# Decay exponents of a Mamba-style mixer: across-tile blocks from broadcast rows and a bias, own-tile blocks in two PSUM banks, output weights scaled in place

**Profiler page.** One profiled execution on the slowest core, in us unless ns is written; L12 is line 12 of the kernel. 1 busy time (PEld: TensorE's weight loads), 2 busy tenths in 40 slices (PEclk: granted clock), 3 DMA queues, 4 the chain that ended last, 5 costly groups with the idle time before them and its releaser, 6 DMA issues.

```text
span 663.9 us, 10987 instructions
## 1 busy us (share of the span) xinstructions
PE 609.0 (92%) x3485; PEld 430.1 (65%) x3485; DVE 453.4 (68%) x766; ACT 394.9 (59%) x532; POOL 432.0 (65%) x373
## 2 busy tenths in 40 slices
PE   3987999999998999999998999999999999989986
PEld 1655567855786567855676557865677567757655
DVE  6796985299724985289734985289735985287845
ACT  4876655666565655666566655766566654752422
POOL 4264899459971799548981799548982899514401
PEclk9998999999998999999999999999999999999979
DMA  8320201020000201020010201020010102900001
GB/s 276 98 64 2 76 3 43 0 75 5 8 37 3 77 3 42 1 74 5 1 43 3 77 3 42 0 75 4 2 43 2 34 3 50 207 5 1 1 0 64
DMA packets 13704, 25.81 MB, mean 39 GB/s; under 512 B 6276, under 2 KB 9732, under 8 KB 13264
## 3 DMA queue, kind: packets, MB, share of 16 engines
q1 hardware_dynamic: 13360, 23.77, 12.8%
q10 hardware_dynamic: 288, 1.31, 0.5%
HBM read 22.21 MB, written 2.03 MB: 37 GB/s over the span
## 4 chain that ended last, share of the span: by engine, by line
POOL 30%; issue 29%; PE 26%; DVE 10%; ACT 2%; DMA 1%; POOLq 1%; SPq 0%; DVEq 0%; ACTq 0%
PE proj L480 10%; POOL y_all L1497 9%; POOL conv L1471 8%; PE misc L571 7%; POOL sq_half L1505 5%; POOL w_lo L1485 4%; DVE conv L1059 2%; PE proj L605 2%; POOL rstd L1513 1%; DMA conv<-xT 1%; POOL sq_sum L1508 1%; POOL wo_nw L1460 1%; PE misc L552 1%; DVE mix_all L1161 1%; DVE mix_all L1088 1%
## 5 line engine op out<-in xcount | busy, mean ns | idle before, releaser
L1471 POOL TENSOR_TENSOR conv<-conv,shifted 128x506 f32<-128x506 f32 x96 | 160.3, 1672 | 121.2 <-DVE conv L1059 120.9
L1088 DVE TENSOR_TENSOR mix_all<-mix_all,score 128x768 f32<-128x768 f32 x112 | 122.5, 1094 | 55.3 <-ACT mix_all L915 55.0
L480 PE MATMUL proj<-x_hi,w_hi 128*128 128x512 f32 x264 | 117.1, 443 | 14.6 <-DVE conv L1059 12.5
L915 ACT ACTIVATE mix_all<-lmat 128x768 f32<-128x768 f32 x112 | 90.3, 807 | 45.3 <-PE lmat L523 45.2
L1059 DVE SCALAR_TENSOR_TENSOR conv<-proj,taps,conv 128x510 f32<-128x510 f32 (+1 forms) x152 | 112.7, 742 | 2.7
L571 PE MATMUL misc<-wo_nw,y_all 128*128 128x256 f32 x448 | 104.4, 383 | 3.9 <-DVE score L1079 3.9
L480 PE MATMUL proj<-x_hi,w_lo 128*128 128x512 f32 x264 | 104.8, 397 | 0.0
L480 PE MATMUL proj<-x_lo,w_hi 128*128 128x512 f32 x264 | 104.1, 394 | 0.0
L871 ACT ACTIVATE conv<-proj,taps 128x512 f32<-128x512 f32 x76 | 58.9, 775 | 69.7 <-PE proj L480 69.5
L571 PEld LDWEIGHTS misc<-wo_nw,y_all 128*128 128x128 f32 x448 | 83.4, 190 | 20.8 <-DVE score L1079 7.1
L1497 POOL TENSOR_TENSOR y_all<-y_all,gate 128x256 f32<-128x256 f32 x112 | 96.0, 864 | 0.0
(11 more groups left out here) (217 smaller groups left out, 991.1 us busy)
## 6 DMA issues: line engine op xcount, KB each, us to landing
w_raw<-w_in SPq DMA_DIRECT2D x14, 640.0 KB, 4.4
wo_raw<-w_out SPq DMA_DIRECT2D x8, 512.0 KB, 4.4
conv<-w_v SPq DMA_DIRECT2D x4, 512.0 KB, 8.4
w_raw<-w_o SPq DMA_DIRECT2D x4, 512.0 KB, 15.9
w_raw<-w_in ACTq DMA_DIRECT2D x2, 640.0 KB, 7.1
conv<-xT SPq DMA_DIRECT2D x2, 512.0 KB, 7.4
acc<-x_rows SPq DMA_DIRECT2D x1, 1024.0 KB, 7.2
cs_l<-cs_l_dram SPq DMA_DIRECT2D x64, 9.0 KB
```

The lines of the kernel that those rows point to most:

```text
L480: mm = pe.matmul(unit_bank(n, u), lhsT=w[:, j, k, :], rhs=x[:, k, half * HALF:(half + 1) * HALF], start=(i == 0), stop=(i == len(parts) - 1))
L915: act.activation(mix_all[:, q % MIXES, :], pair, ACT.Exp, scale=-1.0).then_inc(exp_done, 1)
L1088: dve.tensor_tensor(mix[q % MIXES][:, :, :, :], mix[q % MIXES][:, :, :, :], score[b % 2][:, :].rearrange("p (c l) -> p c l", c=3).unsqueez ...
L1471: pool.tensor_tensor(dst, dst, src, ALU.add).then_inc(conv_done, 1)
```

**Timings so far.**

| what | value |
|---|---|
| time, median of 3 runs (lowest to highest) | 662.29 us (661.92 to 664.61) |
| profiled execution: time / span | 665.68 us / 663.9 us |
| TensorE, VectorE, ScalarE, GpSimd busy | 92%, 68%, 59%, 65% |
| one group in the loop, first GpSimd convolution add to the next group's | 214.89 to 288.67 us |
| ScalarE: exponential 128x768, mean | 807 ns, 112 records |
| ScalarE: SiLU 128x512 from PSUM / 128x1024 | 596 ns / 1055 ns |
| ScalarE: first tap 128x512, scale and bias from columns | 775 ns |
| GpSimd: scaling of the output weights, at 198.77 us | 1.90 us, after 3.26 us idle |
| DMA traffic in all / share of the 16 engines by the kernel's main queue | 25.81 MB / 12.8% |

**Computes.**

```python
dt   = softplus(dt + dt_bias);  Abar = dt * -exp(A_log);  cs = cumsum(Abar, -1)   # per head
# L[l, s] = exp(cs[l] - cs[s]) for s <= l, else 0   (per sequence and head, 256 x 256)
# S[l, s] = C[l] . B[s]                            (per sequence and group)
Y = (S * L) @ (x * dt) + D * x
g = Y * silu(gate);  g = g * rsqrt(mean(g*g over the group) + eps) * norm_weight
out = g @ W_out;     x1 = layernorm(x + out)
```

**Patch.** The own-tile blocks keep the TensorE differences, now 2 x 256 columns in one PSUM bank, the two banks taken in turn, so that a pair waits for the exponential of the pair before the last one. The across block gets no matmul: its 128 x 128 exponent per head is formed by ScalarE from a broadcast row (the target's cumulative sum, loaded to all partitions by DMA, 512 KB for a sequence and group) and a bias column (the source's cumulative sum, transposed once). `wo_raw` is gone: the output weights are loaded into `wo_nw` at the end of the group before and GpSimd scales them in place at the group's step q = 2.

```diff
 def differences(g, q):
-    banks = pair_banks()
     if p == 0: pe.wait_ge(cs_loaded[b % 2], ...)
-    if q >= 1 or not isinstance(g, int) or g >= 1:
-        pe.wait_ge(exp_done, QS * g + q)
-    pe.matmul(banks[:, 0:2 * SEQ], lhsT=s_rows[:, p, 0, :], rhs=l_rows[:, p, 0:2, :, :] ...)
-    pe.matmul(banks[:, 2 * SEQ:2 * BLK], lhsT=s_rows[:, p, 1, :], rhs=l_rows[:, p, 2, :, :] ...).then_inc(l_ready, 1)
+    if q == 0 and not (isinstance(g, int) and g == 0):
+        pe.wait_ge(exp_done, QS * g)
+    if q >= 2:
+        pe.wait_ge(exp_done, QS * g + q - 1)
+    for c in range(2):
+        mm = pe.matmul(pair_bank(q)[:, c * SEQ:(c + 1) * SEQ], lhsT=s_rows[:, p, c, :],
+                       rhs=l_rows[:, p, c, :, :] ..., start=True, stop=True)
+    mm.then_inc(l_ready, 1)

-def exponential(g, q):
-    act.wait_ge(l_ready, QS * g + q + 1)
-    act.wait_ge(y_ready, QS * g + (q + 1 if q else MIXES))
-    act.activation(mix_all[:, q % MIXES, :], pair, ACT.Exp, scale=-1.0).then_inc(exp_done, 1)
+def exponential(g, q, mix_free):
+    if p == 0: act.wait_ge(across_loaded[b % 2], 16 * (2 * g + b // 2 + 1))
+    act.wait_ge(y_ready, mix_free)
+    for i in range(2):
+        act.activation(mix[q % MIXES][:, 1, i, :], across[b % 2][:, 2 * p + i, :], ACT.Exp,
+                       bias=cs_tok[:, b % 2, h], scale=-1.0)
+    act.wait_ge(l_ready, QS * g + q + 1)
+    act.activation(mix[q % MIXES][:, 0:3:2, :, :], pair_bank(q)..., ACT.Exp, scale=-1.0).then_inc(exp_done, 1)

 # SyncE
+def load_across(g, b):
+    sp.dma_start(across[b % 2]..., cs_x_dram[b, h, :]...partition_broadcast(P)).then_inc(across_loaded[b % 2], 16)
 def turn_cs(b):
-    sp.wait_ge(l_ready, QS * g + PAIRS * (b + 1))
+    sp.wait_ge(exp_done, QS * g + PAIRS * (b + 1))
     load_cs(...)
+    load_across(...)
-    sp.wait_ge(wo_scaled, g + 1); sp.dma_start(wo_raw[:, :, :], w_out[g + 1]).then_inc(wo_loaded, 16)   # after gated
+    # at the end of the step
+    sp.wait_ge(misc_ready, misc_no(g, "oa", BATCH - 1) + 1)
+    sp.dma_start(wo_nw[:, :, :], w_out[g + 1]).then_inc(wo_loaded, 16)

 # GpSimd
-    pool.wait_ge(misc_ready, misc_no(g, "oa", BATCH - 1) + 1)      # end of the group
-    scale_out_weights(g + 1, 1 - k, turn + k)
+    if q == 2:
+        scale_out_weights(g, k, turn)                              # wo_nw <- wo_nw * norm weights
```

More of the change, by code:

```diff
@@ L79 @@
 ROWS = HEAD_ROW[1] + 2 * NPART
+CS_STORES = 8
+CS1_STEPS = 10
 MISC = ([("x0", 0), ("x1", 0), ("s", 0)]
@@ L98 @@
 IN_SBUF, ON_ACT = ROOTS[0][1], ROOTS[1][1]
-SQ_STEPS, MAX_STEPS, DT_STEPS, SIM_STEPS, CS_STEPS = 3, 4, 5, 8, 24
+SQ_STEPS, MAX_STEPS, DT_STEPS, SIM_STEPS, CS_STEPS = 3, 4, 5, 8, 19
 V_SEQ, V_NORM, V_EXP, V_ROUTE = 2, 3, 17, 21
@@ L120, in sem @@
             return ctx.enter_context(nc.semaphore(name))
-        cs_l_dram = nc.dram_tensor("cs_l_dram", (BATCH, NPART, 2, HEADS // 2, BLK), BF16, kind="Internal").ap()
+        cs_l_dram = nc.dram_tensor("cs_l_dram", (BATCH, NPART, 2, HEADS // 2, SEQ), BF16, kind="Internal").ap()
         cs_s_dram = nc.dram_tensor("cs_s_dram", (BATCH, NPART, HEADS, SEQ), BF16, kind="Internal").ap()
+        cs_x_dram = nc.dram_tensor("cs_x_dram", (BATCH, HEADS, P), F32, kind="Internal").ap()
         x_hi = sb("x_hi", [P, KT, TOK], F32R)
@@ L134, in bass_mixer_moe_kernel @@
         xdt = [sb(f"xdt{k}", [P, 2, GCH]) for k in range(2)]
-        cs_l = [sb(f"cs_l{k}", [ROWS, PAIRS, 3, 2, P], BF16) for k in range(2)]
+        cs_l = [sb(f"cs_l{k}", [ROWS, PAIRS, 2, 2, P], BF16) for k in range(2)]
         cs_s = [sb(f"cs_s{k}", [ROWS, PAIRS, 2, P], BF16) for k in range(2)]
+        across = [sb(f"across{k}", [P, HG, P]) for k in range(2)]
+        cs_tok = sb("cs_tok", [P, 2, 2 * HEADS])
         mix_all = sb("mix_all", [P, MIXES, 2 * BLK])
@@ L145, in bass_mixer_moe_kernel @@
         sq_sum = [sb(f"sq_sum{k}", [P, SEQ]) for k in range(2)]
-        wo_raw = sb("wo_raw", [P, XT, DM])
         wo_nw = sb("wo_nw", [P, XT, DM])
@@ L184, in bass_mixer_moe_kernel @@
         cs2 = head_rows(5, 2 * P)
-        rest2 = conv[1][:, 5 * HALF + 2 * P:5 * HALF + 4 * P]
-        part_l = y_all[:, :, :].rearrange("h k c -> h (k c)")[:, 0:2 * NPART * BLK // 2] \
+        part_l = y_all[:, :, :].rearrange("h k c -> h (k c)")[:, 0:2 * NPART * SEQ // 2] \
             .bitcast(BF16).rearrange("h (b k l) -> h b k l", b=2, k=NPART)
@@ L219, in bass_mixer_moe_kernel @@
         cs_stored = sem("cs_stored")
+        across_loaded = [sem("across_loaded0"), sem("across_loaded1")]
+        cs_tok_set = sem("cs_tok_set")
         cs_loaded = [sem("cs_loaded0"), sem("cs_loaded1")]
@@ L307, in unit_bank, with pair_bank @@
             return lmat[:, u - 2 * SPLIT_T, :] if 2 * SPLIT_T <= u < CONV_U else proj[:, u % 2, :]
-        def pair_banks():
-            return lmat[:, :, :].rearrange("p a c -> p (a c)")[:, 0:2 * BLK]
+        def pair_bank(q):
+            return lmat[:, q % 2, :]
         def x1_bank(b):
@@ L347, in _ @@
             sp.dma_start(dnw[0][:, :, :], d_norm[0]).then_inc(dnw_loaded[0], 16)
-            sp.dma_start(wo_raw[:, :, :], w_out[0]).then_inc(wo_loaded, 16)
+            sp.dma_start(wo_nw[:, :, :], w_out[0]).then_inc(wo_loaded, 16)
             sp.dma_start(acc[:, :, :], x_rows).then_inc(acc_loaded, 16)
@@ L371, in _ @@
                              neg_s[r0:r0 + HEADS, :, :, :]).then_inc(cs_stored, 16)
-            sp.wait_ge(cs_stored, 6 * 16)
+                sp.dma_start(cs_x_dram[b0:b0 + 2, :, :].rearrange("b h l -> h b l"),
+                             cs2[r0:r0 + HEADS, :].rearrange("h (b l) -> h b l", b=2)).then_inc(cs_stored, 16)
+            sp.wait_ge(cs_stored, CS_STORES * 16)
             sp.wait_ge(rows_copied, 2 * 16)
-            cs_l_rows = cs_l_dram.rearrange("b k i p (c l) -> b i k (p c) l", c=3)
+            cs_l_rows = cs_l_dram.rearrange("b k i p (c l) -> b i k (p c) l", c=2)
             cs_s_rows = cs_s_dram.rearrange("b k (p i) (c l) -> b i k p c l", i=2, c=2)
             def load_cs(g, b):
-                p, n = PAIRS * g, 3 * PAIRS
+                p, n = PAIRS * g, 2 * PAIRS
                 pc = slice(n * g, n * g + n) if isinstance(g, int) else bass.ds(n * g, n)
@@ L387, in load_cs @@
                         .then_inc(cs_loaded[b % 2], 16)
-            load_cs(0, 0)
-            load_cs(0, 1)
+            def load_across(g, b):
+                h = slice(HG * g, HG * g + HG) if isinstance(g, int) else bass.ds(HG * g, HG)
+                sp.dma_start(across[b % 2][:, :, :].rearrange("p h l -> p (h l)"),
+                             cs_x_dram[b, h, :].rearrange("h l -> (h l)").partition_broadcast(P)) \
+                    .then_inc(across_loaded[b % 2], 16)
+            for b in range(2):
+                load_cs(0, b)
+                load_across(0, b)
             def step(g, k, weights, next_group):
@@ L395, in turn_cs @@
                     if b < 2 or next_group:
-                        sp.wait_ge(l_ready, QS * g + PAIRS * (b + 1))
+                        sp.wait_ge(exp_done, QS * g + PAIRS * (b + 1))
                         if b < 2:
                             load_cs(g, b + 2)
+                            load_across(g, b + 2)
                         else:
                             load_cs(g + 1, b - 2)
+                            load_across(g + 1, b - 2)
                 turn_cs(0)
@@ L410, in step @@
                     sp.dma_start(dnw[1 - k][:, :, :], d_norm[g + 1]).then_inc(dnw_loaded[1 - k], 16)
-                    sp.wait_ge(wo_scaled, g + 1)
-                    sp.dma_start(wo_raw[:, :, :], w_out[g + 1]).then_inc(wo_loaded, 16)
                 for b in range(1, BATCH):
@@ L417, in step @@
                         load_weights(g + 2, 1)
+                if next_group:
+                    sp.wait_ge(misc_ready, misc_no(g, "oa", BATCH - 1) + 1)
+                    sp.dma_start(wo_nw[:, :, :], w_out[g + 1]).then_inc(wo_loaded, 16)
             with sp.Fori(0, (GROUPS - 2) // 2) as i:
@@ L517, in differences @@
                     pe.wait_ge(cs_loaded[b % 2], 64 * (2 * g + b // 2 + 1))
-                if q >= 1 or not isinstance(g, int) or g >= 1:
-                    pe.wait_ge(exp_done, QS * g + q)
+                if q == 0 and not (isinstance(g, int) and g == 0):
+                    pe.wait_ge(exp_done, QS * g)
+                if q >= 2:
+                    pe.wait_ge(exp_done, QS * g + q - 1)
                 l_rows, s_rows = cs_l[b % 2], cs_s[b % 2]
[L521 to L525, removed]
+                for c in range(2):
+                    mm = pe.matmul(pair_bank(q)[:, c * SEQ:(c + 1) * SEQ], lhsT=s_rows[:, p, c, :],
+                                   rhs=l_rows[:, p, c, :, :].rearrange("r i l -> r (i l)"), start=True, stop=True)
+                mm.then_inc(l_ready, 1)
             def mixed(g, q):
@@ L575, in project_out @@
                     mm.then_inc(misc_ready, 1)
[L577 to L588, removed]
             def last_out_rows(g, b, t):
@@ L708, in last_step @@
                     if q >= 1:
```

(55 more changed lines are left out.)

**Forecast.** TensorE is 92% busy, but in the pair steps VectorE (5.93 of 6 us) and GpSimd (6.00 of 6) were taken as full beside it. Sum: 662.3 - 3 - 2 + 9 - 2 = 664.3 us; predicted 664, range 652 to 673.

**Outcome.** Slower: a run takes 4.0% more time than it did.

The changed kernel takes 689.87 us (688.73 to 692.31, 4 runs) where the kernel before took 662.24 us: a ratio of 1.0395, 95% interval 1.0361 to 1.0428, so 27.6 us slower. Its profiled execution has a span of 687.5 us, against 663.9; the profiled execution of the kernel before took 665.68 us, over its median, so the spans differ by 23.6 us only.

A forecast was written before the change was run, and what follows sets the result against it.

The forecast's parts named there:

- the largest term: Pair steps: ScalarE's longer exponential lands on a VectorE with no slack, plus 9 us in all, about 2 given back.
- the cost of the longer exponential: ScalarE's pair steps: three instructions for one, about 0.3 us longer than 0.80, charged as 1.2 us a group.
- The two terms put at 0: GpSimd's scaling of the weights (1.90 us) fits its gaps; loads of 512 KB have four steps to land: 0.
- the two credits, 3 and 2 us: Group heads: minus 3 us from TensorE's shorter differences, minus 2 us from an earlier first exponential.
- About 0.3 us longer: ScalarE, each pair: two exponentials of 128 columns overlapped plus the rest take about 0.3 us more than 0.80.
- The 0.3 us is charged in four or five of 16 steps: VectorE without slack takes the delay there: 1.2 us a group, plus 9 us in all, about 2 given back.
- the multiply's 0.06 us of room: In a step with a unit, the exponential ends at 238.00, 0.06 us before VectorE's multiply, leaving no slack.
- The scaling of the weights costs 0: GpSimd: the 1.90 us move from idle time into a stretch where it still has gaps, costing 0.
- The 512 KB loads cost 0: New loads of 512 KB have four steps to land, costing 0.
- A fifth of TensorE's 13 us: Dropped difference columns save 0.1 us a pair, 13 us over 128 pairs; a fifth on the path at group heads, minus 3.
- The first exponential of a group comes sooner: Group head: across part and table load ahead of the wait bring it 0.3 us sooner, minus 2 us.
- The other side, 652 us: VectorE not the limit, ScalarE's idle time absorbs the across part, TensorE's 13 us mostly come off; faster by over 0.5%: 0.32.

**Why the prediction was wrong.**

The prediction was 664 us, range 652 to 673; the kernel took 689.87 us. It put slower ahead of faster by a little (0.36 to 0.32) and had the sign of the largest term. The step that failed is the cost of the longer exponential: it was counted as 0.3 us a step, but the VectorE multiply that came late for it also lost its turn to a GpSimd add and stood 0.85 us more. The two terms put at 0, the scaling of the weights and the new loads, cost several us as well, and the two credits, 3 and 2 us, did not show.

**The main cause.** ScalarE's order in a step is first tap, exponential, oldest tap. The two across exponentials (394 ns each, 0.58 us from first start to the next instruction) stand between the first tap and the own-tile exponential, so the exponential of a pair ends about 0.3 us later. In the seventh pair step of a group VectorE's multiply, which needs it, then started 0.35 us late, 0.27 us behind GpSimd's convolution add instead of 0.11 us ahead, and took 1.81 us where it took 0.96; so in six of the seven groups that have such steps (in the other 1.39 us), in none before. VectorE was full there (5.93 of 6 us before), and where nothing else differed a group became 1.5 to 1.8 us longer.

The scaling of the output weights feeds the same loss. At step q = 2 it holds up a multiply, which took 1.46 us in place of 0.95, and the second convolution add, and the steps behind it come half a microsecond late. With the same two exponentials issued before the first tap the multiply of the seventh step took 0.95 us in three of seven groups, with the scaling alone moved to the group's start in none, with both in all seven.

With the exponentials alone moved the kernel took 675.8 us in place of 689.87, and the time from GpSimd's first convolution add in group 0 to its first in group 6 (six group lengths; 448.4 us before) went from 463.7 to 455.7; 3.9 of the 13.0 us of span that this run gained stand in the last group, where the edit changes nothing. With the scaling at the group's start as well, and the last group's rows loaded ahead of the expert weights, the kernel took 667.92 us, 1.0033 of the kernel before, and the six lengths 450.7. These three placements carry 21.0 of the 23.6 us of span; the ratio fell from 1.0395 to 1.0033.

Point by point:

- *"About 0.3 us longer" for three instructions in place of one.* Right in size: from the start of the first exponential of a pair to the end of the last it was 0.80 us and is now 1.16 us (307.50 to 308.66 us), 0.36 more. The Trainium skill, "ScalarE: Activation LUTs", section "What ACT_TABLE_LOAD costs", gives 280 ns plus 0.833 ns an element for an activation with a bias column, which makes an estimate of 387 ns for 128 elements; the trace has 394.
- *The 0.3 us is charged in four or five of 16 steps, 1.2 us a group, plus 9 us, and later slack gives back 2.* This is the step that failed. The delay did not land on four or five steps: in the first half of a group VectorE waited 0.33 us longer once at the head, at the second multiply, and 0.35 us longer at the seventh. There the prediction counted a delay as a delay and left out that a late multiply also loses its turn to GpSimd and then takes 0.85 us more. It took the multiply's 0.06 us of room from a step in which the first tap ends 0.10 us after the exponential starts, not before. The order and the scaling together account for 13.0 of the 15.3 us of the six lengths, against 7 us forecast for all eight groups. Something was given back, as forecast: in a group with no second loss the eighth multiply came 1.7 us later after the group's first add than before, the sixteenth 1.1 us later.
- *The scaling of the weights costs 0, since GpSimd still has gaps.* Wrong. The 1.9 us do fit into gaps by sum, but at q = 2 they push the second convolution add from 3.29 to 3.74 us behind the first and stretch a full VectorE's multiply by 0.5 us. With the scaling alone moved to the group's start the six lengths fell by 2.6 us; moved together with the across exponentials, both gave 13.0 where the latter alone gave 8.0.
- *The 512 KB loads cost 0, since they have four steps to land.* Right in the loop, where no wait for them stands out, and wrong in the last group: there the same queue holds 4 MB of expert weights ahead of them, issued 5.2 us before ScalarE's table load of that group where it was 19.6 us, because SyncE now first waits to load the last output weights. ScalarE waited 5.02 us for the rows. With the rows loaded first, last group and tail went from 90.3 to 84.8 us (84.1 before).
- *A fifth of TensorE's 13 us comes off the time, minus 3.* The saving is there on TensorE (0.11 us a pair, 14 us), and the changed kernel shows none of it in its time. Even with the exponentials, the scaling and the last rows moved as told, TensorE waited 13.1 us more for VectorE than before, and a group without a loop turn took 73.61 us against 73.78.
- *The first exponential of a group comes sooner, minus 2.* Not at the turn of the loop, where ScalarE's pause grew from 2.48 to 4.27 us; between turns the first multiply of a group came 2.66 us after the first differences, before 2.73, 0.07 us sooner, and in the two groups behind the loop 2.76 in place of 2.40.
- *The other side, 652 us,* would have needed VectorE not to be the limit. In the pair steps it was.

**Left open.** With the three placements mended the kernel is still 2.6 us of span above the kernel before. The two group lengths that hold a turn of the hardware loop are 0.5 and 2.2 us longer than before, the other four together 0.4 us shorter, so most of what is left stands at the turns. ScalarE's pause there (2.48 and 2.23 us before, 4.29 and 4.69 then) is long enough to cover it, but it was not isolated. With every bias column at a fixed address the pause was 4.36 and 4.27 us, with one across exponential a pair in place of two 4.36 and 4.33, so neither the address arithmetic nor the number of exponentials explains it. What else the loop body holds was not tried. The last group and tail took 86.4 us in one kernel that leaves its order of work as in the changed one, where it took 90.3; that variation of 4 us limits what a single run can say of it.

**What to carry to other kernels.**

Where two engines that can hold each other up, as this multiply and this add did, run at nine tenths and more and a third hands one of them its input just in time, a longer instruction on the third can cost more than its length (here 0.35 us of delay became 1.2): look up what becomes ready at the same moment on the neighbouring engine and who wins. Work that an in-order engine can do early belongs ahead of the instruction it would otherwise delay, and a sum of gaps does not make room for a block that falls between two adds that other engines wait for. For a new load, read what stands ahead of it on its queue in every stage, the last one included.

**What the runs showed of the hardware.**

A VectorE multiply of two SBUF tensors (128x768) took 0.95 us when it started first and 1.81 to 2.00 us when a GpSimd add had started 0.08 to 0.27 us earlier; the add took 1.92 to 1.98 us in the steps where the multiply had started first and 1.26 to 1.27 us where it had itself, and the busy time of the two together was 282.8 us before and 282.3 after; the wait stands inside the instruction's busy time, so VectorE's busy share hides it. ScalarE's pause at the turn of the hardware loop was 2.2 to 2.5 us with one exponential a pair and 4.2 to 4.7 us with two or three instructions in its place, with dynamic or fixed addresses alike. An across load of 512 KB landed in a median of 4.0 us, and in 11.7 us when 4 MB of other loads had been issued on the same queue in the 14 us before it.
